# Mask and counts of a graph layer: shorter scores, whole count rows, inverse root by one power step

## The chip, the cores and the metric

The kernel runs on one core of a Trainium2 chip, written directly for its engines: TensorE (PE), VectorE (DVE), ScalarE (ACT), GpSimd (POOL) and SyncE (SP, which issues the DMAs). The metric is device time of one execution in microseconds. Three runs of the kernel before gave 895.45, 896.74 and 894.08 us, median 895.45.

## The reference

x is (64, 128, 1024), adj is a 128x128 weight, gumbel (1024*1024, 2), bias (128). In short:

```python
h = max(layernorm(x, axis=-1), 0)                 # per (batch, row) over 1024 nodes
xp = transpose(h, (2, 0, 1)); x_avg = xp.mean(axis=1)
x_norm = x_avg / max(norm(x_avg), 1e-12)
sim = (x_norm @ x_norm.T + 1) * 0.5
A = (sim + gumbel0 > 1 - sim + gumbel1)           # 1024 x 1024, not symmetric
nmask = clip(clip(A + A.T, 0, 1) + eye, 0, 1)
common = nmask @ nmask.T                          # counts
W = A * where(valid, common / max_common * common, 0)   # valid: linked and common > 1
deg = W.sum(axis=0); dinv = deg ** -0.5 (0 where deg is 0)
out = x + transpose((dinv W dinv).T applied to xp @ adj) + bias
```

The factor 1/max_common falls out between W and the two dinv.

## The kernel before

A node's row block is 128 nodes; there are NB = 8 of them, and T = 128 is the partition axis of an x tile (128x1024, 512 KB). The program has these stages. Each engine runs its own list in the order written; semaphores are the only link between lists.

First pass, 16 groups of 4 tiles, a loop of 4 groups at a time. SP loads tiles into 16 slots (`xring` and `region_a`), each as soon as ScalarE has read the tile 16 before (`h_made`). VectorE: `tile_moments` (two `bn_stats`, lines 634 and 635), `variance` (lines 642 and 645, signal `ve_made`), and between them `keep_rn` (line 651), which saves scale and shift of a group two back, and the reciprocal of the root (line 710). ScalarE: `root` (line 443), four `normalise` (line 439) per group into a ring of 8 `h1` tiles, and `keep_xw` (line 448). GpSimd: `newton` (lines 390 to 400), six steps of 4 elements which make the inverse root and the shift (signal `rstd_made`, for which ScalarE waits), and `add` (line 408) of tiles k = 0 and 1 of every group into `pool_sum`. TensorE adds tiles k = 2 and 3 with a unit matrix into the PSUM tile `sum_ps` (line 1043), and makes eight cached products with the weight (`make_xw`, line 1031).

Join: VectorE adds the two sums to `x_sum` (line 740); squares, norms over partitions (1064), root, a refinement on columns (`refine`), `diag_n` and its row by TensorE (1072), and `x_nrm` (761). VectorE also prepares parts of pass 2's operands there (`low_plain`, lines 733 and 729).

Cosines, `SIM_PIECES`: TensorE multiplies a row block of `x_nrm` with all of it (1108) into `big[i % 2]`; ScalarE makes `sim_h` = (c+1)/2 (495) and `one_m` = 1 - sim_h (500), VectorE `score0` (778), GpSimd `score1` (428), VectorE compares them to the mask `adj_m` (787). Gumbel blocks (1 MB each) go through a ring of six buffers. TensorE sums mask and turned mask (`own_rows` 1080, `turned` 1084, `own_node` 1088) into `sym_ps`, ScalarE (506) and VectorE (793) turn that into `nm_m`.

Counts, `PIECES`: TensorE computes the row block from the diagonal rightwards only (1156); the part left of it is turned from earlier rows, which VectorE keeps in `c16` (808), by matmuls with the unit matrix (1163). ScalarE squares (517), VectorE masks the diagonal (820) and multiplies with the mask (823), ScalarE makes the fp16 high part (511), GpSimd (433), and VectorE for the last block (799), the low part, and `degree` (1138) sums both over partitions with a column of ones. Then ScalarE's root (527), VectorE's column steps (831 to 834), `diag_d` (839), its row `r_ps` by TensorE (1178), and `to_b` (852), the scaled matrix as operands `tt` of pass 2.

Pass 2: 32 pairs of batch entries; TensorE multiplies (1217 for the first two, 1198 and 1189 later), VectorE drains to `gout`, SP stores.

Of the kernel before, what the change touches and what calls it, by code (L numbers as in the profile page):

```python
# [6 lines left out]
def bass_preln_graph_layer(  # L7
# [41 lines left out]
    G_RING = 6  # L49
# [4 lines left out]
    C_DOWN = 1.0 / 8  # L54
    A_ONE = C_DOWN ** 2
# [11 lines left out]
    PIECES = [(i, 0, N) for i in range(NB - 1)] + [(NB - 1, 0, HALF), (NB - 1, HALF, N)]  # L67
# [4 lines left out]
    with ctx:  # L72
# [3 lines left out]
        def sem(name):  # L76
# [25 lines left out]
        gum = [goutf[:, 0:2 * N], goutf[:, 2 * N:4 * N], nm_f[:, 2 * N:4 * N], xring_f[:, 0:2 * N],  # L102
               xring_f[:, 2 * N:4 * N], nm_f[:, 0:2 * N]]
        sim_h = [region_a[:, s, :] for s in (0, 1)]
        one_m = [region_a[:, s, :] for s in (2, 3)]
        score0 = [region_a[:, s, :] for s in (4, 5)]
        score1 = [region_a[:, s, :] for s in (6, 7)]
# [4 lines left out]
        c16 = xring[:, 4:8, :].rearrange("p a n -> p (a n)").bitcast(fp16).rearrange(  # L112
            "p (a n) -> p a n", n=N)
        a_hi = adj_m
        a_lo = goutf.bitcast(fp16).rearrange("p (a n) -> p a n", n=N)
        diag_d = gout[:, 2, :]
        t_spare = xring[:, 6:8, :].rearrange("p a n -> p (a n)").rearrange("p (j n) -> p j n", n=HALF)
        region_f = region_a[:, :, :].rearrange("p a n -> p (a n)")
# [28 lines left out]
        threes = sb("threes", [P, 4])  # L147
# [5 lines left out]
        rnorm = sb("rnorm", [P, NB])  # L153
        dinv = sb("dinv", [P, NB])
# [9 lines left out]
        deg_ps = xwp[0][:, 0:NB]  # L164
# [16 lines left out]
        g_loaded = [sem(f"g_loaded{s}") for s in range(G_RING)]  # L181
# [5 lines left out]
        sd_made = sem("sd_made")  # L187
        y0_made = sem("y0_made")
        rstd_made = sem("rstd_made")
        h_made = sem("h_made")  # L190
# [12 lines left out]
        simh_made = sem("simh_made")  # L203
        onem_made = sem("onem_made")
        score0_made = sem("score0_made")
        score1_made = sem("score1_made")
# [1108 lines left out]
```

## Time and profile before

| | us |
|---|---|
| median of 3 runs | 895.45 |
| profiled execution, its own time | 894.29 |
| span of its trace | 892.5 |
| granted TensorE clock, mean | 0.963 |
| first pass, to the last `ve` | 108.66 |
| `x_sum` begins | 122.69 |
| first cosine / last compare | 131.36 / 170.70 |
| counts begin / last degree | 178.42 / 214.80 |
| first matmul of pass 2 | 224.79 |

Times are counted from the start of the span. In an order of time a row gives start, duration, engine, line, operation, output<-inputs and how many instructions were merged; the time from start to start can be shorter than a duration, since an engine begins an instruction before the last has fully ended.

### The profile page before, as it was taken

The page shows a single profiled execution, that of the slowest core. Times are in us where ns is not written, and L with a number is a line of the kernel's source. Part 1 is how long each engine was busy: PE and PEld are TensorE (multiplying, and loading weights), DVE is VectorE, ACT ScalarE, POOL GpSimd, SP SyncE. Part 2 cuts the span into 40 slices and gives each one's busy share as a digit, 9 for nine tenths or more (in the row PEclk, how much of TensorE's full clock was granted, in tenths as well). Part 3 has the DMA queues.
Part 4 walks back from the last instruction along what each step waited for, and adds up shares of the span by engine and source line. Part 5 has one row for each costly group of instructions (what it writes and reads, how often), then busy time and mean ns, then how long its engine had stood idle before and what let it go on. Part 6 is the DMA issues. An engine that isn't in the chain of part 4 may idle for free.

```text
span 892.5 us, 13744 instructions
## 1 busy us (share of the span) xinstructions
PE 808.2 (91%) x4734; PEld 420.6 (47%) x4734; DVE 665.6 (75%) x995; ACT 473.4 (53%) x533; POOL 140.4 (16%) x157
## 2 busy tenths in 40 slices
PE   1878776583999999999999999999999999999998
PEld 0434342343444455555555555555555555555553
DVE  7999979888997667666666677677677676666763
ACT  3778846244443655555555555555555555555550
POOL 3889837434000000000000000000000000000000
PEclk9988989695899999999999999999999999999999
DMA  9999812201043232222222222323322222222112
GB/s 355 407 322 329 332 48 94 95 1 48 0 142 139 105 121 109 95 94 94 94 94 94 94 94 97 115 107 115 122 102 94 94 94 94 94 94 95 48 60 82
DMA packets 29115, 109.48 MB, mean 123 GB/s; under 512 B 3360, under 2 KB 3488, under 8 KB 28064
## 3 DMA queue, kind: packets, MB, share of 16 engines
q1 hardware_dynamic: 29088, 109.13, 32.6%
q8 instruction: 16, 0.26, 0.1%
q14 instruction: 11, 0.09, 0.0%
HBM read 75.56 MB, written 33.55 MB: 122 GB/s over the span
## 4 chain that ended last, share of the span: by engine, by line
PE 76%; DVE 9%; POOL 7%; issue 5%; ACT 2%; DMA 1%; POOLq 0%; SPq 0%; DVEq 0%; ACTq 0%
PE psum L1198 60%; PE psum L1189 8%; PE psum L1217 5%; POOL tt L408 5%; DVE tt L787 2%; DVE region_a L823 2%; PE psum L1156 1%; DVE stats L634 1%; DVE stats L635 1%; DVE region_a L820 1%; ACT tt L439 1%; DMA xring<-in_x_dram 1%; DVE region_a L778 1%; PE psum L1178 0%; PE psum L1084 0%
## 5 line engine op out<-in xcount | busy, mean ns | idle before, releaser
L1198 PE MATMUL psum<-tt,aop 128*128 128x512 f16 x1260 | 279.1, 379 | 0.5 <-DVE gout L930 0.5
L1198 PE MATMUL psum<-tt,region_a 128*128 128x512 f16 x1260 | 279.1, 379 | 0.4 <-DVE gout L930 0.4
L1198 PEld LDWEIGHTS psum<-tt,aop 128*128 128x128 f16 x1260 | 122.1, 98 | 142.8 <-issue 1.0
L1198 PEld LDWEIGHTS psum<-tt,region_a 128*128 128x128 f16 x1260 | 122.0, 98 | 142.7 <-issue 0.9
L939 DVE SCALAR_TENSOR_TENSOR gout<-psum,w_back,gout 128x512 f32<-128x512 f32 x90 | 67.4, 749 | 64.8 <-PE psum L1198 64.8
L930 DVE SCALAR_TENSOR_TENSOR gout<-psum,w_back,xring 128x512 f32<-128x512 f32 x120 | 89.4, 746 | 23.9 <-PE psum L1198 22.7
L602 ACT ACTIVATE s<-psum 128x512 f32<-128x512 f32 x28 | 16.7, 597 | 152.9 <-PE psum L1189 152.9
L947 DVE TENSOR_TENSOR region_a<-region_a 128x1024 f16<-128x1024 f32 x56 | 68.6, 1225 | 33.0 <-ACT region_a L593 33.0
L1043 PE MATMUL psum<-tt,ident 128*128 128x512 f32 x128 | 68.9, 690 | 25.8 <-ACT tt L439 25.8
L1189 PEld LDWEIGHTS psum<-w,region_a 128*128 128x128 f16 x1344 | 79.7, 98 | 13.4 <-issue 0.5
L1189 PE MATMUL psum<-w,region_a 128*128 128x128 f16 x1344 | 84.2, 219 | 0.0
L408 POOL TENSOR_TENSOR tt<-tt 128x1024 f32<-128x1024 f32 x32 | 76.2, 2382 | 2.9 <-ACT tt L439 1.4
L559 ACT ACTIVATE region_a<-s 128x512 f16<-128x512 f32 x60 | 37.8, 630 | 68.3 <-DVE s L995 27.9
L532 ACT ACTIVATE xring<-xring,bias_c 128x1024 f32<-128x1024 f32 x64 | 69.6, 1136 | 0.0
L589 ACT ACTIVATE region_a<-xring,rn_pair 128x1024 f32<-128x1024 f32 x56 | 68.8, 1228 | 0.0
L593 ACT ACTIVATE region_a<-xring,rn_pair 128x1024 f16<-128x1024 f32 x56 | 68.8, 1228 | 0.0
L559 ACT ACTIVATE aop<-s 128x512 f16<-128x512 f32 x60 | 37.7, 630 | 57.4 <-DVE s L995 25.9
L1043 PEld LDWEIGHTS psum<-tt,ident 128*128 128x128 f32 x128 | 27.1, 222 | 62.3 <-ACT tt L439 32.9
L984 DVE TENSOR_TENSOR s<-psum,s 128x512 f32<-128x512 f32 x28 | 19.4, 691 | 36.2 <-ACT s L602 36.2
L439 ACT ACTIVATE tt<-xring,rn 128x1024 f32<-128x1024 f32 x32 | 37.9, 1230 | 9.4 <-POOL rn L400 9.4
L847 DVE TENSOR_TENSOR aop<-s,aop 128x512 f16<-128x512 f32 x60 | 41.1, 687 | 2.2 <-ACT aop L559 1.0
L847 DVE TENSOR_TENSOR region_a<-s,region_a 128x512 f16<-128x512 f32 x60 | 41.2, 687 | 1.7 <-ACT region_a L559 0.5
(150 smaller groups left out, 807.0 us busy)
## 6 DMA issues: line engine op xcount, KB each, us to landing
xring<-in_x_dram SPq DMA_DIRECT2D x96, 512.0 KB, 4.7
out_dram<-gout SPq DMA_DIRECT2D x64, 512.0 KB, 2.6
region_a<-in_x_dram SPq DMA_DIRECT2D x32, 512.0 KB, 6.4
gout<-in_L_gnn_gumbel_dram SPq DMA_DIRECT2D x4, 1024.0 KB, 6.4
tt<-in_L_gnn_gumbel_dram SPq DMA_DIRECT2D x2, 1024.0 KB, 8.2
xring<-in_L_gnn_gumbel_dram SPq DMA_DIRECT2D x2, 1024.0 KB, 12.0
gout<-in_adj_dram SPq DMA_DIRECT2D x1, 64.0 KB, 4.9
bias_c<-in_L_gnn_bias_dram SPq DMA_DIRECT2D x1, 0.5 KB, 16.0
```

Source lines behind the costliest of these rows:

```text
L408: nc.gpsimd.tensor_tensor(pool_sum, pool_sum, h1[(4 * u + k) % 8], ALU.add).then_inc(pool_added, 1)
L532: nc.scalar.activation(x_of(u, e), x_of(u, e), ACT.Identity, bias=bias_c[:, 0:1]).then_inc(xb_made, 1)
L559: nc.scalar.activation(out, src, ACT.Copy).then_inc(a_hi_made, 1)
L589: nc.scalar.activation(h32[e], x_of(u, e), ACT.Relu, bias=rn_pair[:, par, 2 * e + 1:2 * e + 2], scale=rn_pair[:, par, 2 * e:2 * e + 1])
L593: nc.scalar.activation(h16[e][:, 0, :], x_of(u, e), ACT.Relu, bias=rn_pair[:, par, 2 * e + 1:2 * e + 2], scale=rn_pair[:, par, 2 * e:2 * e ...
L847: nc.vector.tensor_tensor(out, src, hi, ALU.subtract).then_inc(a_lo_made, 1)
L930: nc.vector.scalar_tensor_tensor(out=dst, in0=bank, scalar=w_back[:, 0:1], in1=x_of(u, e)[:, c * HALF:(c + 1) * HALF], op0=ALU.mult, op1=A ...
L939: nc.vector.scalar_tensor_tensor(out=dst, in0=bank, scalar=w_back[:, 0:1], in1=dst, op0=ALU.mult, op1=ALU.add).then_inc(drained, 1)
L947: nc.vector.tensor_tensor(h16[e][:, 1, :], h32[e], h16[e][:, 0, :], ALU.subtract).then_inc(h_lo, 1)
L1043: mm = nc.tensor.matmul(sum_ps[:, c:c + HALF], ident[:, :], h_tile[:, c:c + HALF], start=(first and u == 0 and k == 2), stop=(last and u = ...
L1189: mm = nc.tensor.matmul(xwp[e][:, j * P:(j + 1) * P], h16[e][:, a, j * P:(j + 1) * P], w16[:, b, :], start=((a, b) == pairs[0]), stop=((a, ...
L1198: mm = nc.tensor.matmul(bank, a[:, j * P:(j + 1) * P], tt[:, t, part, j, :], start=(opens and j == 0 and a is hi and part == 0), stop=(j = ...
```

## The change

First pass: the six-step `newton` on GpSimd, ScalarE's `root` and VectorE's reciprocal are replaced by `spread` on GpSimd (power of -0.5, product, negation), directly on `ve`. `keep_rn` moves from VectorE to ScalarE. GpSimd adds 6 of 16 tiles instead of 8 (`POOL_ADDS`), TensorE 10. `variance` waits for `rstd_made` of three groups back. A root on a column of ones is put ahead of ScalarE's loop.

Cosines: for each gumbel block VectorE makes `less` = gumbel1 - gumbel0, in place, and one compare of the cosine in PSUM with `less` replaces both scores: c > g1 - g0 is the same condition. All 8 gumbel blocks have their own place (three in `region_a`), loaded as the tiles there are read. `low_plain(0)` moves into the cosine loop, its high parts to ScalarE. TensorE's waits on `simh_made` become waits on `adj_made`.

Counts: every row block is computed whole, 16 matmuls of 512 columns, in three PSUM tiles (`row_ps`); `c16`, the turning and `PIECES` are gone. VectorE multiplies the counts in PSUM with the mask into fp16 `m16` and masks its diagonal block; ScalarE squares `m16` into `a_m`. The degrees are the diagonal of M^T M: `degree` multiplies each 128x128 block of `m16` with itself into `gram_ps`, accumulating over row blocks; VectorE then takes the diagonal with the unit matrix and two reduces, and ScalarE's root follows. High and low parts of A on ScalarE, GpSimd and VectorE are gone. SP's loads 4 and 5 wait for `rrow_done`.

```diff
+        gum = ([goutf[:, 0:2 * N], goutf[:, 2 * N:4 * N], nm_f[:, 2 * N:4 * N], xring_f[:, 0:2 * N],
+                xring_f[:, 2 * N:4 * N]] + [region_f[:, 2 * N * s:2 * N * (s + 1)] for s in range(3)])
+        less = [g[:, 0:N] for g in gum]
...
+        POOL_ADDS = ((0, 0), (1, 0), (1, 1), (2, 0), (3, 0), (3, 1))
+        PE_ADDS = tuple((u, k) for u in range(4) for k in range(4) if (u, k) not in POOL_ADDS)
...
+            for i in range(5, NB):
+                for s in range(8 + 2 * (i - 5), 10 + 2 * (i - 5)):
+                    sp.wait_ge(h_made, 4 * GROUPS - 15 + s)
                 load_gumbel(i)
...
-            sp.wait_ge(common_done, len(PIECES))
+            sp.wait_ge(rrow_done, 1)
...
+            def spread(q, count, signal, base):
+                pool.wait_ge(ve_made, count)
                 r, m = rn[:, q, 0, :], rn[:, q, 1, :]
-                nc.gpsimd.tensor_tensor(t, y, y, ALU.mult).then_inc(pool_step, 1)
+                nc.gpsimd.tensor_tensor(r, ve4[:, q, :], minus_half[:, :], ALU.pow).then_inc(pool_step, 1)
                 pool.wait_ge(pool_step, base + 1)
-                nc.gpsimd.tensor_tensor(t, t, v, ALU.mult).then_inc(pool_step, 1)
+                nc.gpsimd.tensor_tensor(m, mv[:, q, :, 0], r, ALU.mult).then_inc(pool_step, 1)
                 pool.wait_ge(pool_step, base + 2)
-                nc.gpsimd.tensor_tensor(t, threes[:, :], t, ALU.subtract).then_inc(pool_step, 1)
-                pool.wait_ge(pool_step, base + 3)
-                nc.gpsimd.tensor_tensor(r, y, t, ALU.mult).then_inc(pool_step, 1)
-                pool.wait_ge(pool_step, base + 4)
-                nc.gpsimd.tensor_tensor(m, mv[:, q, :, 0], r, ALU.mult).then_inc(pool_step, 1)
-                pool.wait_ge(pool_step, base + 5)
                 nc.gpsimd.tensor_tensor(m, zeros[:, :], m, ALU.subtract).then_inc(signal, 1)
...
+                    spread(u % 2, it * 4 + (u + 1), rstd_made, it * 8 + (base1 + 2 * u))
+                    if u == 2:
+                        add(it, 1, 1)
+                    elif u == 0 and not first:
+                        add(it - 1, 3, 1)
                     add(it, u, 0)
...
+                            before = ((u + 2) % 4, k)
+                            whole = it if u >= 2 else it - 1
+                            if before in POOL_ADDS:
+                                act.wait_ge(pool_added, whole * 6 + (POOL_ADDS.index(before) + 2))
                             else:
-                                act.wait_ge(h_used, g * 2 + (k - 5))
+                                act.wait_ge(h_used, whole * 10 + (PE_ADDS.index(before) + 1))
+                            if k == 3 and u % 2:
                                 act.wait_ge(xw_done, it * 2 + u // 2)
-                        if k == 2 and not (last and u == 3):
-                            act.wait_ge(ve_made, g + 2)
-                            root((u + 1) % 2, sd_made)
                         normalise(x1[4 * u + k], h1[(4 * u + k) % 8], u % 2, k, h_made)
+                    nc.scalar.activation(kept_rn(g), rn[:, u % 2, :, :].rearrange("p a k -> p (a k)"),
+                                         ACT.Copy).then_inc(rn_saved, 1)
...
+            for i in range(NB):
+                act.wait_ge(m_made, i + 1)
+                nc.scalar.activation(a_m[:, i, :], m16[:, i, :], ACT.Square).then_inc(a_made, 1)
...
+                if not (isinstance(n, int) and n < 3):
+                    dve.wait_ge(rstd_made, n - 2)
...
-                    if not (first and u == 1):
-                        keep_rn(g - 2, u % 2)
-                    dve.wait_ge(sd_made, g + 1)
-                    nc.vector.reciprocal(y0[:, u % 2, :], sd[:, u % 2, :]).then_inc(y0_made, 1)
...
+            def make_less(i):
+                dve.wait_ge(g_loaded[i], 16)
+                nc.vector.tensor_tensor(less[i], gum[i][:, 1:2 * N:2], gum[i][:, 0:2 * N:2],
+                                        ALU.subtract).then_inc(less_made, 1)
+            for i in range(4):
+                make_less(i)
+            dve.wait_ge(h_used, GROUPS // 4 * 10)
+            dve.wait_ge(pool_added, GROUPS // 4 * 6 + 1)
             for h in range(2):
                 nc.vector.tensor_tensor(halves(x_sum)[h], halves(sum_ps)[h], halves(pool_sum)[h],
                                         ALU.add).then_inc(xsum_made, 1)
+            make_less(4)
...
+                dve.wait_ge(sim_done, p + 1)
+                dve.wait_ge(less_made, i + 1)
+                nc.vector.tensor_tensor(adj_m[:, i, c0:c1], big[i % 2][:, c0:c1], less[i][:, c0:c1],
                                         ALU.is_gt).then_inc(adj_made, 1)
+                if 1 <= p <= 3:
+                    make_less(p + 4)
+                if 5 <= p <= 6:
+                    low_plain(0, p - 5)
...
+            for i in range(NB):
                 dve.wait_ge(common_done, i + 1)
-                nc.vector.tensor_copy(c16[:, i, (i + 1) * P:N], big[i % 2][:, (i + 1) * P:N]).then_inc(c16_made, 1)
-            keep_common(0)
-            for p, (i, c0, c1) in enumerate(PIECES):
-                if i + 1 < NB - 1:
-                    keep_common(i + 1)
-                dve.wait_ge(sq_common, p + 1)
-                if c0 <= i * P < c1:
-                    on_diag = a_m[:, i, i * P:(i + 1) * P]
-                    nc.vector.scalar_tensor_tensor(out=on_diag, in0=on_diag, scalar=A_ONE, in1=on_diag,
-                                                   op0=ALU.is_gt, op1=ALU.mult).then_inc(more_than_one, 1)
-                    dve.wait_ge(more_than_one, i + 1)
-                nc.vector.tensor_tensor(a_m[:, i, c0:c1], a_m[:, i, c0:c1], adj_m[:, i, c0:c1],
-                                        ALU.mult).then_inc(a_made, 1)
-            low_a(NB - 1)
-            low_a(NB)
+                nc.vector.tensor_tensor(m16[:, i, :], row_ps[i % 3], adj_m[:, i, :], ALU.mult).then_inc(m_kept, 1)
+                m_self = m16[:, i, i * P:(i + 1) * P]
+                dve.wait_ge(m_kept, i + 1)
+                nc.vector.scalar_tensor_tensor(out=m_self, in0=m_self, scalar=1.0, in1=m_self,
+                                               op0=ALU.is_gt, op1=ALU.mult).then_inc(m_made, 1)
+            dve.wait_ge(deg_done, 1)
+            for h in range(2):
+                nc.vector.tensor_tensor(halves(on_diag)[h].rearrange("p (j n) -> p j n", n=P),
+                                        halves(gram_ps)[h].rearrange("p (j n) -> p j n", n=P),
+                                        ident[:, :].rearrange("p (a n) -> p a n", a=1).broadcast_to([P, 4, P]),
+                                        ALU.mult).then_inc(ondiag_made, 1)
+            for h in range(2):
+                dve.wait_ge(ondiag_made, h + 1)
+                nc.vector.tensor_reduce(deg[:, 4 * h:4 * h + 4], halves(on_diag)[h].rearrange("p (j n) -> p j n", n=P),
+                                        AX.X, ALU.add).then_inc(deg_made, 1)
...
-            pe.wait_ge(simh_made, sim_upto(NB - 1))
+            pe.wait_ge(adj_made, sim_upto(NB - 1))
...
+            def degree(i):
+                pe.wait_ge(m_made, i + 1)
+                for j in range(NB):
+                    m = m16[:, i, j * P:(j + 1) * P]
+                    mm = nc.tensor.matmul(gram_ps[:, j * P:(j + 1) * P], m, m, start=(i == 0 and j * P % HALF == 0),
+                                          stop=(i == NB - 1), skip_group_check=True)
                 return mm
-            for i, c0, c1 in PIECES:
-                dst = big[i % 2]
-                banks = range(c0, c1, HALF)
-                if i >= 2:
-                    pe.wait_ge(sq_common, i - 1)
+            for i in range(NB):
+                if i >= 3:
+                    pe.wait_ge(m_made, i - 2)
                 for kb in range(NB):
                     if i == 0:
                         pe.wait_ge(nm_odd if kb % 2 else nm_even, kb // 2 + 1)
-                    for c in banks:
-                        left = max(c, i * P)
-                        if left < c + HALF:
-                            mm = nc.tensor.matmul(dst[:, left:c + HALF], nm_m[:, kb, i * P:(i + 1) * P],
-                                                  nm_m[:, kb, left:c + HALF], start=(kb == 0), stop=(kb == NB - 1),
-                                                  skip_group_check=True)
-                if i >= 1:
-                    pe.wait_ge(c16_made, i)
-                for j in range(c0 // P, min(i, c1 // P)):
-                    mm = nc.tensor.matmul(dst[:, j * P:(j + 1) * P], c16[:, j, i * P:(i + 1) * P], ident16[:, :],
-                                          start=(j * P % HALF == 0 and i * P >= (j + 4) * P), stop=True,
-                                          skip_group_check=True)
+                    for c in range(0, N, HALF):
+                        mm = nc.tensor.matmul(row_ps[i % 3][:, c:c + HALF], nm_m[:, kb, i * P:(i + 1) * P],
+                                              nm_m[:, kb, c:c + HALF], start=(kb == 0), stop=(kb == NB - 1),
+                                              skip_group_check=True)
                 mm.then_inc(common_done, 1)
-                if i >= 4 and c0 == 0:
+                if i >= 4:
                     degree(i - 4)
-            degree(NB - 4)
-            degree(NB - 3)
-            degree(NB - 2)
-            degree(NB - 1)
-            degree(NB).then_inc(deg_done, 1)
+            for i in range(NB - 4, NB):
+                mm = degree(i)
+            mm.then_inc(deg_done, 1)
```

## Rows read from the trace of the kernel before

**Rows 1.** Busy time by stage: start:end, length, busy us per engine, PEclk, DMA share, GB/s.
```profile
17.70:108.66 90.96, 71.36 (x222) 36.60 (x223) 89.57 (x226) 73.26 (x76) 80.18 (x112) 0.92 0.97 361
108.66:122.69 14.03, 9.40 (x20) 3.76 (x19) 12.39 (x8) 8.02 (x8) 11.09 (x10) 0.88 0.01 5
122.69:131.36 8.67, 7.18 (x49) 7.07 (x49) 4.84 (x19) 3.28 (x6) 0.00 (x0) 0.80 0.10 19
131.36:170.70 39.34, 22.57 (x75) 9.56 (x75) 37.50 (x26) 18.09 (x22) 26.56 (x10) 0.87 0.35 130
170.70:178.42 7.72, 6.83 (x50) 4.69 (x48) 3.61 (x4) 3.69 (x4) 0.00 (x0) 0.56 0.01 2
178.42:214.80 36.38, 23.11 (x255) 14.54 (x252) 33.00 (x29) 16.45 (x19) 16.71 (x7) 0.82 0.08 30
...
224.79:892.50 667.71, 662.90 (x4056) 340.52 (x4056) 465.55 (x628) 342.38 (x392) 0.00 (x0) 1.00 0.26 96
```

**Rows 2.** Order of time, VectorE, first pass: start, duration, engine, line, what.
```profile
23.29 0.69 DVE L634 BATCH_NORM_STATS2 stats<-region_a 128x6 f32<-128x512 f32 x1
...
24.49 1.20 DVE L651 COPY rn_kept<-rn 128x8 f32<-128x8 f32 x1
25.60 0.17 DVE L710 RECIPROCAL y<-sd 128x4 f32<-128x4 f32 x1
...
108.49 0.17 DVE L645 TENSOR_SCALAR ve<-mv 128x4 f32<-128x4 f32 x1
```

**Rows 3.** Order of time, all engines, end of the first pass.
```profile
106.08 4.80 POOL L408 TENSOR_TENSOR tt<-tt 128x1024 f32<-128x1024 f32 x2
...
108.57 2.34 DVE L651 COPY rn_kept<-rn 128x8 f32<-128x8 f32 x1
...
112.17 0.20 POOL L398 TENSOR_TENSOR rn<-mv,rn 128x4 f32<-128x4 f32 x1
...
112.45 0.20 POOL L400 TENSOR_TENSOR rn<-zeros,rn 128x4 f32<-128x4 f32 x1
112.61 7.94 POOL L408 TENSOR_TENSOR tt<-tt 128x1024 f32<-128x1024 f32 x3
```

**Rows 4.** Order of time, TensorE and ScalarE, end of the first pass.
```profile
103.61 3.70 PE L1043 MATMUL psum<-tt,ident 128*128 128x512 f32 x8 [2.87 <-ACT tt L439]
...
107.14 1.95 PE L1031 MATMUL psum<-w_s,tt 128*128 128x128 f32 x16
...
111.13 1.00 ACT L448 ACTIVATE cache<-psum 128x1024 f32<-128x1024 f32 x1
...
112.69 4.64 ACT L439 ACTIVATE tt<-region_a,rn 128x1024 f32<-128x1024 f32 x4 [0.56 <-POOL rn L400]
```

**Rows 5.** Busy time of the stretch 10 to 20 us.
```profile
10.00:20.00 10.00, 1.35 (x2) 0.68 (x3) 9.72 (x35) 4.84 (x6) 4.14 (x10) 1.00 1.03 414
```

**Rows 6.** Order of time, all engines, cosines.
```profile
146.19 1.23 DVE L778 TENSOR_TENSOR region_a<-region_a,xring 128x1024 f32<-128x1024 f32 x1
146.23 3.43 POOL L428 TENSOR_TENSOR region_a<-region_a,xring 128x1024 f32<-128x1024 f32 x1 [1.25 <-ACT region_a L500]
...
146.73 3.63 PE L1108 MATMUL psum<-xring 128*128 128x512 f32 x4
147.34 3.41 DVE L787 TENSOR_TENSOR tt<-region_a 128x1024 f16<-128x1024 f32 x1
...
150.92 1.94 PE L1108 MATMUL psum<-xring 128*128 128x512 f32 x4
```

**Rows 7.** Order of time, TensorE and VectorE, end of the mask.
```profile
177.92 0.61 PE L1084 MATMUL psum<-ident,tt 128*128 128x128 f16 x8
...
178.62 1.22 DVE L793 TENSOR_SCALAR tt<-psum 128x1024 f16<-128x1024 f32 x1 [1.47 <-PE psum L1088]
```

**Rows 8.** Order of time, TensorE and VectorE, counts.
```profile
178.42 6.64 PE L1156 MATMUL psum<-tt 128*128 128x512 f16 x32
...
186.03 0.28 DVE L820 SCALAR_TENSOR_TENSOR region_a<-region_a 128x128 f32<-128x128 f32 x1
```

**Rows 9.** Order of time, TensorE, row of r.
```profile
216.93 3.78 PE L1178 MATMUL psum<-gout,ones 128*128 128x128 f32 x16 [2.04 <-DVE gout L839]
```

More of the change, by code:

```diff
@@ L101, in bass_preln_graph_layer @@
         goutf = gout[:, :, :].rearrange("p a n -> p (a n)")
[L102 to L107, printed above, removed]
+        region_f = region_a[:, :, :].rearrange("p a n -> p (a n)")
+        gum = ([goutf[:, 0:2 * N], goutf[:, 2 * N:4 * N], nm_f[:, 2 * N:4 * N], xring_f[:, 0:2 * N],
+                xring_f[:, 2 * N:4 * N]] + [region_f[:, 2 * N * s:2 * N * (s + 1)] for s in range(3)])
+        less = [g[:, 0:N] for g in gum]
         x_sum = xring[:, 4, :]
@@ L153, in bass_preln_graph_layer @@
         rnorm = sb("rnorm", [P, NB])
+        deg = sb("deg", [P, NB])
         dinv = sb("dinv", [P, NB])
@@ L180, in bass_preln_graph_layer @@
         x_loaded = [sem(f"x_loaded{s}") for s in range(16)]
-        g_loaded = [sem(f"g_loaded{s}") for s in range(G_RING)]
+        g_loaded = [sem(f"g_loaded{s}") for s in range(NB)]
         dve_step = sem("dve_step")
@@ L411, in pass1 @@
                 for u in range(4):
-                    newton(u % 2, y0_made, it * 4 + (u + 1), rstd_made, it * 20 + (base1 + 5 * u))
-                    if not (first and u == 0):
-                        add(*((it, u - 1) if u else (it - 1, 3)), 1)
+                    spread(u % 2, it * 4 + (u + 1), rstd_made, it * 8 + (base1 + 2 * u))
[3 more added lines that the diff above has]
+                        add(it - 1, 3, 1)
                     add(it, u, 0)
@@ L440, in normalise @@
                                      scale=rn[:, q, 0, k:k + 1]).then_inc(signal, 1)
-            def root(q, signal):
-                nc.scalar.activation(sd[:, q, :], ve4[:, q, :], ACT.Sqrt).then_inc(signal, 1)
             def keep_xw(c, u):
@@ L484, in _, with high_op, sums @@
             keep_xw(CACHED - 1, 3)
[L485 to L501 removed]
+            def high_op(out, src):
+                nc.scalar.activation(out, src, ACT.Copy).then_inc(a_hi_made, 1)
+            def sums(n, par):
+                for i, s in ((OP_S1, s_1), (OP_S2, s_2), (OP_S4, s_4), (OP_S3, s_3)):
+                    act.wait_ge(s_made, 4 * n + (i - 7))
+                    high_op(op_rest(par, i, 0), s)
+            act.wait_ge(xw_kept, 4)
+            for p in range(2):
+                if p:
+                    act.wait_ge(a_lo_made, 6)
+                for e in range(2):
+                    nc.scalar.activation(op_plain(p, e, 0), kept_xw(2 * p + e), ACT.Copy).then_inc(a_hi_made, 5 if e else 1)
             for i in range(0, NB, 2):
@@ L555, in _ @@
             high_t(3, T_3, quarter(0, 1))
-            def high_op(out, src):
-                nc.scalar.activation(out, src, ACT.Copy).then_inc(a_hi_made, 1)
-            def sums(n, par):
-                for i, s in ((OP_S1, s_1), (OP_S2, s_2), (OP_S4, s_4), (OP_S3, s_3)):
-                    act.wait_ge(s_made, 4 * n + (i - 7))
-                    high_op(op_rest(par, i, 0), s)
             def next_kept(n, high_t4):
@@ L1038, in pass1 @@
                     g = it * 4 + u
-                    for k in (2, 3):
+                    for k in range(4):
+                        if (u, k) in POOL_ADDS:
+                            continue
                         h_tile = h1[(4 * u + k) % 8]
@@ L1043, in pass1 @@
                             mm = nc.tensor.matmul(sum_ps[:, c:c + HALF], ident[:, :], h_tile[:, c:c + HALF],
-                                                  start=(first and u == 0 and k == 2),
+                                                  start=(first and u == 0 and k == 1),
                                                   stop=(last and u == 3 and k == 3), skip_group_check=True)
```

169 lines of the change are left out of this document (31 added, 138 removed).

## The prediction

> **What bounds the kernel now.** I read the table of stages first [rows 1]. From 224.79 us on, TensorE is busy 662.90 of 667.71 us at granted clock 1.00: pass 2 is a TensorE wall, and the change touches nothing in it. All that can move lies in the 224.79 us ahead of it, in four stages: the first pass over x (to 108.66, its last `ve`), the join of the sums (to 122.69), the cosines (131.36 to 170.70) and the counts (178.42 to 214.80), with short chains between. In none of them is TensorE the limit (busy share 0.57 to 0.78); VectorE is busy 89.57 of 90.96, 37.50 of 39.34 and 33.00 of 36.38 us. So I then read VectorE's order of time.
>
> In the first pass one group of four tiles takes 6.50 us (17.70 to 108.66 is 14 groups). VectorE has eight `bn_stats` (two of them take 1.20 from 23.29 to 24.49, so 0.60 each), the aggregate and `ve`, and, between two `bn_stats`, the copy `keep_rn` of 8 elements, 1.20 us long, and a reciprocal of 0.17 [rows 2]. Eight elements don't need 1.2 us: the copy lasts until GpSimd's two adds end (106.08 + 4.80 = 110.88, the copy from 108.57 to 110.91) [rows 3]. The two engines pace each other, because GpSimd's next Newton chain needs the reciprocal behind the copy. In the cosines the same thing is plainer: `score0` takes 1.23 us alone, but `score1` on GpSimd and `adj` on VectorE, both of two SBUF tensors and begun within about a microsecond of each other, show 3.43 and 3.41 [rows 6]. They run one after the other: 1.2 + 2.2.
>
> **First pass.** Removed on VectorE: `keep_rn` (24.49 to 25.60: 1.11 on the path) and the reciprocal (0.09 up to the next `bn_stats`). 6.50 - 1.20 = 5.30 us a group. The other engines are near it. ScalarE: four `normalise` take 4.64 with the last one's tail, 4.55 start to start; every second group a copy of 1.00; plus the new copy of 8 elements, an estimate of 0.15 by VectorE's 0.17 for 4: 5.2 [rows 2, 4]. TensorE: 10 adds per 16 tiles instead of 8; two adds (eight instructions) take 3.70, so 1.72 each; with two `make_xw` of 1.95 this is (17.2 + 3.9)/4 = 5.3, at the full clock [rows 4]. DMA: 2.10 MB a group at the 414 GB/s of the stretch 10 to 20 us is 5.07 [rows 5]. GpSimd: 1.5 adds of 2.36 are 3.5, and `spread` is three small steps for Newton's six; two of them cost 0.28 each start to start (112.17, 112.45) [rows 3]. The third is `pow`, which the trace doesn't show. Bounds: the 128x4 step of 0.20 us from below, the longest GpSimd instruction of this pass, 2.4 us, from above, and far beyond if it works element by element. I take 0.5, being nearest to the row with the same shape; up to 1.3 it costs nothing, as GpSimd has 5.4 - 3.5 - 0.6. The new wait in `variance` is for `rstd_made` of three groups back; all of VectorE's list stands behind it, but `spread` is less than one group late, so it ends no idle time. Four engines within 3% of each other will stumble over one another: I take 5.45. Ahead of 17.70 a root and a reciprocal go, two small steps like the 0.17 above, 0.4 with their signals. `ve` of the last group: 17.3 + 14 x 5.45 = 93.6 (before 108.66).
>
> **Join.** Before, `x_sum` began 14.0 us behind the last `ve`: 2.3 of `keep_rn` behind GpSimd, 1.8 to the end of Newton (112.65), 4.6 of ScalarE beside GpSimd's last three adds, which take 7.94 [rows 3, 4]. Now `spread` 1.1, ScalarE 4.6, two adds 4.8 of which one hides: 8.8 in all if nothing disturbs. Something does: four `make_less` stand ahead of `x_sum` on VectorE, each a two-tensor SBUF operation of 1.2, just when GpSimd does `spread` and its last adds. By [rows 6] they alternate, so the three steps of `spread` each wait for one: 1.2 + 0.5 + 1.2 + 0.2 + 1.2 + 0.2 = 4.5 to `rstd` instead of 1.1; then 4.6 of ScalarE, 1.7 of TensorE, 0.4 of signals: 11.2. `x_sum` at 104.8 (before 122.69): -17.9. The eight gumbel blocks (8.39 MB) behind 33.6 MB of x need 101 us at 414 GB/s; the fourth lands near 93, the last near 103. The moved loads are hidden unless the rate is lower.
> A rule of the Trainium skill, GPSIMD Engine Reference, section Key points, says that GpSimd shares its SBUF interfaces with VectorE and they contend when VectorE has two SBUF inputs. By that rule the join is 11.2 as summed and not 8.8, and the cosines, now with no GpSimd work and one PSUM input in `adj`, are free of it; the pair in [rows 6] agrees with it.
> From `x_sum` to the first cosine: 8.67 as before; VectorE is busy 4.84 of it, so `make_less(4)` fits its wait for the norms [rows 1]. The cosines begin at 113.5.
>
> **Cosines.** Per row two ScalarE steps, two sums and a compare become one compare out of PSUM. TensorE needs 1.72 a row at full clock (four instructions in 1.94 with tail [rows 6]). VectorE: eight rows of compare at 1.25 (`nm` reads 1024 columns of PSUM in 1.22 [rows 7]), three `make_less` at 1.17, two `low_plain` at 1.17, 15.9, plus a start of 1.3: 17.4 with two short stalls on the double buffer, against 39.3: -21.9. If the PSUM compare were as slow as 1.5, +2.
> Added wait: TensorE's rows 2 and 3 of `sym` use the cosines' banks, and now wait for the last compare, not for a ScalarE copy. Behind it stand two `own_rows` (two 512-column matmuls each, 0.9 in all by the 0.216 below), 22 `turned` at 0.61/8 = 0.076 [rows 7], 1.7, and four `own_node`, 0.3: 3.0 with the signal to `sym_done` instead of 1.0. `low_plain(1)` hides in that. Rows 4 to 7 then go at 1.1, not 1.8, as TensorE comes from busy stretches. The counts then begin 8.8 behind the last compare (before 7.7): +1.1.
>
> **Counts.** Before, a row waits on ScalarE's square, on c16 and on the mask, and shares SBUF with GpSimd's low parts. Now TensorE computes all 8 x 16 matmuls of 512 columns; 32 records of two rows (one of them with a short half) take 6.64 [rows 8], so 0.216 each: 27.7. VectorE per row: 1.25 + 0.28 (the diagonal, [rows 8]) + 0.1, ScalarE one square of the same width, both inside the 3.46 of a row, three banks deep. `degree` is 8 turned-size matmuls, 0.6; three of them end before row 7 does, one more behind it, then VectorE's 1.65, then the last 0.6: 27.7 + 1.8 + 1.65 + 0.6 + 0.15 = 31.9, against 36.4: -4.5.
> **Degrees.** New between `deg_done` and the root: two masked PSUM reads of 512, half of 1.22 and a fixed part, 0.68, and two reduces. The trace has no such reduce: 0.60 is the pass over 512 columns in `bn_stats`, 1.2 twice that; I take 0.63. 2.7 in all (1.9 to 3.9). The old chain then stands: root, column steps, diag, row of `r` (3.78 at the half clock, as TensorE idles ahead of it), `to_b`, first product [rows 9]: 0. The x loads 4 and 5 go out at `rrow_done`; their bias step stands behind a whole pair of pass 2, over 40 us later, so nothing waits; behind that wait on SP stand only loads 5 to 7.
>
> **Sum.** -17.9 - 21.9 + 1.1 - 4.5 + 2.7 = -40.5. Pass 2 begins at 184.3. The profiled execution took 894.29 us in all (span 892.5), so 853.8; the median is 1.2 above it: 855 us.
>
> **Rivals.**
> (a) The first pass keeps its pace. For it: the DMA share reads 0.97 already at the pass's 361 GB/s [rows 1], and a `pow` of 2.4 us would hold GpSimd at 3.5 + 0.6 + 2.4 = 6.5 a group. Against: 414 GB/s at 10 to 20 us with the same transfers, and GpSimd's short rows. 14 x 1.05 = 14.7 less gain: 870 us.
> (b) TensorE stays at half clock in the cosines. Now the stage shows 0.87, with a row of 3.63 beside one of 1.94 [rows 6]. Eight rows at 3.4 and the `sym` work between them are 29 us, not 17.4: 867 us. Against: TensorE would be busy some 15 of 17 us. The Trainium skill, TensorE: Matmul & The Clock Gate, Part 1, has the throttled state as the default that activity releases; by that (b) is bound to stretches with long idling, and the full clock after busy stretches in [rows 4, 6] agrees.
> (c) The other side: `pow` is slow code. Each group then costs 4.1 + p on GpSimd, which alone delivers `rstd`. It decides above p = 4.2: then 14 x (8.3 - 5.45) = 40 eats the whole sum. At p = 5 the kernel takes 855 + 14 x 3.65 + 4.5 = 911 us. For: `pow` isn't one of the operations in the rows; against: an operand of only 4 elements per partition.
> (d) Everything overlaps better: pass at 5.30, join 8.8, `r` at full clock: -2.1 - 2.4 - 1.9: 848 us, and down to 845.
>
> **How the numbers follow.** Forecast 0.68 (848 to 862), (a) 0.12, (b) 0.07, (c) 0.06, (d) 0.07. The range 846 to 871 holds the forecast, (a), (b) and half of (d), some 0.85 less mis-sized terms. A change under 0.3% can't be told from none here; 852 to 871 is 3 to 5% faster. Faster 0.93, same 0.01, slower 0.06 (case c).
>
> **What would show it.** The time between last `ve` rows: 5.4 to 5.5 a group; the new `pow` row under 1.3 us; `x_sum` some 11 us behind the last `ve`, with `make_less` or `spread` stretched to twice its length; compares 1.25 us and 17 to 18 us for the cosines at clock 1.00; 3.46 us per count row with TensorE busy throughout; about 4.9 us between the last `degree` and the row of `r`. I am wrong if the group stays above 6 us, if the cosines take over 22, or if pass 2 gets longer.

## The result, and the profile after

The changed kernel takes 857.95 us (median of 4 runs, 857.88 to 858.33) against 895.19 us (median of 4 as well): a ratio of 0.9584, 95% interval 0.9567 to 0.9600. The profiled execution has a span of 856.2 us. The forecast was 855 us. It comes out near by errors of opposite sign that cancel in part, and one of them is large: the pace of the first pass. That they cancel is luck.

The same table of stages as in [rows 1], of the changed kernel; start:end and length, then busy us of PE, PEld, DVE, ACT, POOL, then granted clock, DMA share, GB/s:

```profile
17.05:101.50 84.45, 75.43 (x255) 38.98 (x254) 82.30 (x198) 72.20 (x79) 69.31 (x63) 1.00 1.00 393
101.50:112.30 10.80, 7.61 (x18) 2.84 (x16) 4.55 (x4) 5.61 (x6) 7.93 (x5) 1.00 0.76 285
112.30:120.90 8.60, 7.10 (x49) 7.13 (x50) 5.98 (x19) 4.17 (x6) 0.00 (x0) 0.80 0.01 2
120.90:137.40 16.50, 15.71 (x48) 6.68 (x46) 16.20 (x22) 2.15 (x3) 0.00 (x0) 1.00 0.36 118
137.40:145.33 7.93, 6.57 (x75) 4.67 (x76) 5.90 (x6) 3.90 (x4) 0.00 (x0) 1.00 0.06 21
145.33:176.72 31.39, 31.39 (x195) 16.11 (x192) 13.35 (x17) 8.12 (x9) 0.00 (x0) 1.00 0.00 1
176.72:188.72 12.00, 3.34 (x17) 3.08 (x17) 9.38 (x26) 4.82 (x6) 0.00 (x0) 0.85 0.25 88
188.72:856.20 667.48, 662.64 (x4056) 340.43 (x4056) 465.62 (x628) 342.46 (x392) 0.00 (x0) 1.00 0.26 96
```

| stage | before | forecast | after | after - forecast |
|---|---|---|---|---|
| a group of the first pass | 6.50 | 5.45 | 6.03 | +0.58 |
| last `ve` | 108.66 | 93.6 | 101.50 | +7.9 |
| join, to `x_sum` | 14.03 | 11.2 | 10.80 | -0.4 |
| to the first cosine | 8.67 | 8.67 | 8.60 | -0.1 |
| cosines | 39.34 | 17.4 | 16.50 | -0.9 |
| mask | 7.72 | 8.8 | 7.93 | -0.9 |
| counts | 36.38 | 31.9 | 31.39 | -0.5 |
| last degree to pass 2 | 9.99 | 12.7 | 12.00 | -0.7 |
| pass 2 begins | 224.79 | 184.3 | 188.72 | +4.4 |
| pass 2 | 667.71 | 667.7 | 667.48 | -0.2 |

The whole gain lies ahead of pass 2, 36.1 us of it in the profile; the cosines give 22.8, the first pass and the join 10.4, the counts with their degrees 3.0. In the table, "last `ve`" and "pass 2 begins" are points in time, the others durations.

What went otherwise is the pace of the first pass. VectorE, GpSimd and ScalarE over two groups, in order of time (start, duration, engine, line, what; idle time ahead and who ended it in brackets):

```profile
72.66 4.82 POOL L387 TENSOR_TENSOR tt<-tt 128x1024 f32<-128x1024 f32 x2
...
75.96 0.30 DVE L586 BATCH_NORM_AGGREGATE mv<-stats 128x2 f32<-128x12 f32 x3
...
76.29 1.21 DVE L589 TENSOR_SCALAR ve<-mv 128x4 f32<-128x4 f32 x1
...
77.58 1.02 POOL L375 TENSOR_TENSOR rn<-ve,minus_half 128x4 f32<-128x4 f32 x1
...
79.27 4.64 ACT L408 ACTIVATE tt<-region_a,rn 128x1024 f32<-128x1024 f32 x4 [0.80 <-POOL rn L379]
...
80.66 2.36 POOL L387 TENSOR_TENSOR tt<-tt 128x1024 f32<-128x1024 f32 x1 [1.51 <-ACT tt L408]
...
82.75 0.30 DVE L589 TENSOR_SCALAR ve<-mv 128x4 f32<-128x4 f32 x1
```

GpSimd's chain closes on itself. In the group with two adds it spends 1.5 on `spread` and 4.8 on the adds (72.66 to 77.48); in the group with one it spends 1.5 on `spread`, idles 1.51 for ScalarE's first tile, and adds for 2.36. Together this is 12.0 us for two groups, though its busy time is only 69.31 of 84.45. VectorE's `ve`, 0.17 us by itself, is held until the adds end: 76.29 + 1.21 = 77.50. The chain of waits from 70 to 90 us (start, length, what) says the same; GpSimd's adds, line 387, have 49.7% of it:

```profile
72.67 1.46 POOL tt L387
74.12 0.95 issue
75.11 2.36 POOL tt L387
77.48 0.07 issue
77.58 1.02 POOL rn L375
```

### The profile page after: what moved, and what is told of

It reads as the page before. It is cut to its first block, busy times and chain, and to the rows that moved or that the text cites. A ratio compares the mean times of both kernels' runs of the same rounds, so it can differ in the third digit from the quotient of the medians.

```text
span 856.2 us, 13465 instructions
## 1 busy us (share of the span) xinstructions
PE 812.7 (95%) x4706; PEld 421.2 (49%) x4706; DVE 615.3 (72%) x953; ACT 449.3 (52%) x506; POOL 83.3 (10%) x84
## 4 chain that ended last, share of the span: by engine, by line
PE 82%; POOL 6%; DVE 5%; issue 4%; ACT 2%; DMA 1%; POOLq 0%; SPq 0%; ACTq 0%; DVEq 0%
PE psum L1101 62%; PE psum L1092 9%; PE psum L1120 5%; POOL tt L387 3%; PE psum L1069 3%; POOL rn L375 2%; ACT tt L408 1%; DVE stats L576 1%; DVE stats L577 1%; DMA xring<-in_x_dram 1%; DVE tt L711 1%; PE psum L962 0%; PE psum L1058 0%; PE psum L1081 0%; PE psum L991 0%
## 5 line engine op out<-in xcount | busy, mean ns | idle before, releaser
L962 PE MATMUL psum<-tt,ident 128*128 128x512 f32 x160 | 73.6, 608 | 13.0 <-ACT tt L408 13.0
L387 POOL TENSOR_TENSOR tt<-tt 128x1024 f32<-128x1024 f32 x24 | 56.7, 2363 | 13.7 <-ACT tt L408 13.0
L962 PEld LDWEIGHTS psum<-tt,ident 128*128 128x128 f32 x160 | 29.7, 194 | 51.3 <-issue 30.5
L408 ACT ACTIVATE tt<-xring,rn 128x1024 f32<-128x1024 f32 x32 | 37.1, 1230 | 16.5 <-POOL rn L379 16.5
## 6 DMA issues: line engine op xcount, KB each, us to landing
tt<-in_L_gnn_gumbel_dram SPq DMA_DIRECT2D x1, 1024.0 KB, 11.9
```

What stands on the lines that cost most here:

```text
L387: nc.gpsimd.tensor_tensor(pool_sum, pool_sum, h1[(4 * u + k) % 8], ALU.add).then_inc(pool_added, 1)
L962: mm = nc.tensor.matmul(sum_ps[:, c:c + HALF], ident[:, :], h_tile[:, c:c + HALF], start=(first and u == 0 and k == 1), stop=(last and u = ...
```

## Experiments: what sets the pace of the first pass

Theory T is the one just read: GpSimd's chain sets the pace, with the idle place and the uneven adds. Times below are medians; the kernel before ran beside each on the same chip, and the changed kernel was run again beside the first three experiments.

> The changed kernel itself, beside the experiments on the same chip, as their base. Both theories: 858 us, first pass 6.03 us a group, x_sum about 112.3.

Measured: 860.25 us (857.69 to 866.98 over four runs), ratio 0.963 (0.9581 to 0.9678); the profiled one took 857.69. Group 6.04 us, `x_sum` at 112.14. So two executions of four were 5 and 9 us slower than the others; the run that fills TensorE's idle places comes back to that. Medians that lie 3 us apart do not tell two kernels apart here, and what follows rests on the traces where the medians are that close.

**The power step out.**

```diff
-tensor_tensor(r, ve4[:, q, :], minus_half[:, :], ALU.pow)
+tensor_tensor(r, ve4[:, q, :], minus_half[:, :], ALU.mult)
```

> The power step of spread is a product of the same shape (scale and mask are then other values; the instruction counts stay). Theory T (GpSimd's own chain of spread, the wait for ScalarE's first tile and three adds per two groups sets 12.0 us per two groups): the 1.02 us step becomes 0.20, so the group with two adds goes from 6.5 to 5.7 and the one with one add down to VectorE's 5.4; 11.1 per two groups, -6 us in the pass, about 852 us. Rival D (DMA at 410 GB/s, or TensorE's 5.3 at the full clock plus signals, is the limit): within 1 us of 858.

Scale and mask then have other values; the instructions stay. Measured: 855.16 us (853.12 to 859.23), 5.1 below the changed kernel, with intervals that overlap. The trace shows it: last `ve` at 95.10, 6.3 earlier, group 5.61. Rival D falls: DMA and TensorE let the pass go faster than 6.03. `x_sum` is 4.7 us earlier (107.45), not 6.3: the last adds took 5.25 us for 3.70.

**Adds in halves, first try.** At u = 1 and 3 the second tile's first half is added behind the whole add; the other half ahead of the whole add of the next group.

> GpSimd's six adds per 16 tiles stay, but the second tiles are added in two halves of 512 columns, one half in each group, so each group has 1.5 adds. Theory T: every group is 1.53 + 3.8 + 0.1 = 5.4 on GpSimd, VectorE's ve is no longer due inside an add, and the pace is VectorE's own 5.4: 14 x 0.6 = 8 us less, about 850 us. Rival U (only the total of GpSimd's work counts, not its spread over the groups; two more instructions cost 0.2 each): same or 1 us slower. Rival D (DMA or TensorE sets the pace): within 1 us of 858.

Measured: 861.08 us, no gain, last `ve` 1.5 us later (102.87), and `ve` still held (76.93, 1.52 us). Two groups take 12.3 us:

```profile
72.97 1.01 POOL L375 TENSOR_TENSOR rn<-ve,minus_half 128x4 f32<-128x4 f32 x1
...
74.48 1.27 POOL L390 TENSOR_TENSOR tt<-tt 128x512 f32<-128x512 f32 x1
76.05 2.36 POOL L390 TENSOR_TENSOR tt<-tt 128x1024 f32<-128x1024 f32 x1 [0.30 <-ACT tt L413]
...
81.53 3.78 POOL L390 TENSOR_TENSOR tt<-tt 128x1024 f32<-128x1024 f32 x2 [1.43 <-ACT tt L413]
85.27 1.01 POOL L375 TENSOR_TENSOR rn<-ve,minus_half 128x4 f32<-128x4 f32 x1
```

The expectation failed, for a reason within T that it had left out: a half moved from behind the idle place to the group that has the idle place (1.43) makes that group 6.8 us long. Balance of work does nothing while the wait stays in one of the two groups.

**No `ve`.** The addition of 1e-5 and the instruction go; `pow` reads the variance.

> VectorE's 4-element ve is left out, and with it the added 1e-5; the power step reads the variance itself. Nothing of VectorE's first pass then touches what GpSimd's adds hold. Theory T (GpSimd's chain paces, the stretched ve of 1.1 to 1.4 us only shows that VectorE waits for it): 11.8 instead of 12.0 per two groups and 0.3 of latency, -2 us, 856. Rival L (VectorE is the pace, and what it loses is the stretched ve): 0.17 + 0.5 us less a group, 14 x 0.6 = -8 us, 850.

Measured: 859.99 us. VectorE now runs free and ends its statistics at 90.8 us, 10 us earlier than before the edit, and that gains little: GpSimd's `pow` rows still stand 11.7 us apart for two groups, 0.3 less than with `ve`, and `x_sum` comes at 112.94.

```profile
64.31 1.02 POOL L375 TENSOR_TENSOR rn<-mv,minus_half 128x4 f32<-128x4 f32 x1
...
76.03 1.02 POOL L375 TENSOR_TENSOR rn<-mv,minus_half 128x4 f32<-128x4 f32 x1
...
87.79 1.02 POOL L375 TENSOR_TENSOR rn<-mv,minus_half 128x4 f32<-128x4 f32 x1
```

Rival L falls: the held `ve` was in the main a sign of the wait, not its cost. The 2 us that T expected are there in the pass and lost again behind it: `make_less` now meets `spread` of two groups, and the last adds took 5.40 us for 3.70.

**Adds one group behind, in halves.** The new order of GpSimd's adds, in short; its three last adds then stand behind the loop, ScalarE's and VectorE's waits count accordingly, and `spread` waits for `rn_saved` of two groups back.

```diff
 spread(u)
-if u == 2: add(it, 1, 1)
-if u == 0: add(it - 1, 3, 1)
-add(it, u, 0)
+u == 0: add(it - 1, 3, 0); add(it - 1, 3, 1, half 0)
+u == 1: add(it - 1, 3, 1, half 1); add(it, 0, 0)
+u == 2: add(it, 1, 0); add(it, 1, 1, half 0)
+u == 3: add(it, 1, 1, half 1); add(it, 2, 0)
```

> GpSimd's adds run one group behind, so none waits for ScalarE's first tile, and the second tiles are added in two halves: every group holds one whole and one half add. Theory T (GpSimd's chain sets the pace, in the group with one add by its 1.5 us wait for ScalarE's first tile, which the halves alone left standing): 1.53 + 3.75 + 0.1 = 5.4 in each group, VectorE's 5.4 beside it, so 5.5 instead of 6.03: last ve 7 us earlier, median 7 us below the changed kernel, about 851. Rival D (DMA at 410 GB/s or TensorE sets the pace from below 6.0): last ve no more than 2 us earlier.

Measured: 856.85 us (853.59 to 857.51), ratio 0.9553 (0.9532 to 0.9575), against the 851 expected; by the median it is not told apart from the changed kernel. The pass, though, does what T says. All `ve` rows show 0.17, the last ends at 94.94, a group takes 5.55 us, and GpSimd waits for VectorE, not the other way:

```profile
67.13 1.02 POOL L377 TENSOR_TENSOR rn<-ve,minus_half 128x4 f32<-128x4 f32 x1 [0.17 <-DVE ve L603]
...
68.67 3.74 POOL L392 TENSOR_TENSOR tt<-tt 128x1024 f32<-128x1024 f32 x2
72.54 1.02 POOL L377 TENSOR_TENSOR rn<-ve,minus_half 128x4 f32<-128x4 f32 x1
...
74.07 3.73 POOL L392 TENSOR_TENSOR tt<-tt 128x512 f32<-128x512 f32 x2
```

But of 6.6 us won by the last `ve`, `x_sum` keeps 2.7 (109.58 for 112.30). The join grew from 10.8 to 14.6: GpSimd enters it with five adds for two (98.34, 9.98 us, with waiting), ScalarE's second tile waits 0.96 for the first of them, and TensorE, idle 3.51 us for ScalarE, does its last adds at the half clock:

```profile
98.34 9.98 POOL L392 TENSOR_TENSOR tt<-tt 128x512 f32<-128x512 f32 x5
...
103.05 6.50 PE L976 MATMUL psum<-tt,ident 128*128 128x512 f32 x8 [3.51 <-ACT tt L422]
```

The same eight instructions took 3.70 in [rows 4].

## Experiments: the parts, by undoing them

**First pass of the kernel before** in the changed kernel: Newton, root, reciprocal, `keep_rn` on VectorE, 8 and 8 adds.

> The changed kernel with the first pass of the kernel before (six-step Newton, root, reciprocal, save of scale and shift on VectorE, 8 and 8 adds). By the traces the last ve goes from 101.5 back to 108.7 and the join from 10.8 to 14 or, with four make_less among GpSimd's adds, more: +10 to +12 us, 868 to 870. Rival: the first pass's gain is hidden, since the gumbel blocks come late anyway: under +5.

Measured: 872.18 us, ratio 0.9743 (0.9726 to 0.9761): 14.2 above the changed kernel's 857.95, 11.9 above its second measurement. The last `ve` ends at 109.04 (108.66 in the kernel before), `x_sum` begins at 124.16. The gain of the first pass is real and not hidden behind the gumbel loads.

**Counts and degrees of the kernel before** in the changed kernel.

> The changed kernel with the counts and degrees of the kernel before (row blocks from the diagonal rightwards, the rest turned, high and low parts, sums over a column of ones). By the traces: counts 31.4 become 36.4 and the link from the last degree to the row of r 4.6 becomes 2.1, so +2.5 us: 860.5. Rival P (whole rows also keep TensorE at the full clock, which the old form loses, in counts and row of r): +4 or more. Rival Z (the counts part gained nothing, as its own new chain eats it): within 1 us.

Measured: 862.91 us, ratio 0.9654 (0.9622 to 0.9685), 2.7 above the second measurement of the changed kernel, with intervals that overlap. The traces give it more cleanly: from the first count to pass 2 46.2 us (145.67 to 191.84), for the changed kernel's 43.4 (145.33 to 188.72) and 43.8 in its second measurement. Its counts stage:

```profile
145.67:182.10 36.43, 23.47 (x255) 14.85 (x252) 30.74 (x27) 16.25 (x19) 16.69 (x7) 0.79 0.08 30
```

TensorE is busy 23.5 of 36.4 us at clock 0.79 there, and 31.39 of 31.39 at 1.00 in the changed kernel: it does 8 us more work in 5 us less time. That the new form also keeps the clock is inside the 5; the row of r hardly profited (3.60 us here, 3.34 there). Rival P is not wholly out, however: pass 2 took 668.66 us behind the old counts, 668.08 and 667.48 in the changed kernel's two traces, with the granted clock of its first 28 us at 0.90, 0.92 and 0.94. With that the new form is worth 2.9 to 4.0 us, and these traces do not say how much of the part in pass 2 is chance.

## Experiments: join and cosines

**`make_less` behind the last `rstd`.** Added ahead of the first `make_less`: a wait for the last `rstd_made`.

> The four make_less ahead of x_sum wait for the last rstd. Theory of the join (VectorE's and GpSimd's two-input SBUF operations alternate, so spread takes 3.4 instead of 1.5): rstd 1.9 earlier, but GpSimd's last two adds now meet make_less and take up to 2.4 longer; x_sum 0 to 1.9 earlier, 856 to 858. Rival (no such alternation, the stretch has another cause): x_sum later by the held-up make_less, +1 or more.

Measured: 860.91 us. `pow` is back at 1.02 and `rstd` comes 1.65 us behind `ve`, where the changed kernel needs 3.47 (101.50 to 104.97, with `pow` at 1.94), so the alternation in `spread` was real. It came back at the other end, as the expectation allowed: `make_less` 3.37 and 3.36 us beside GpSimd's 6.46 for two adds, and `x_sum` (112.51) right behind the last of them.

```profile
102.03 1.02 POOL L375 TENSOR_TENSOR rn<-ve,minus_half 128x4 f32<-128x4 f32 x1
...
105.04 6.46 POOL L387 TENSOR_TENSOR tt<-tt 128x1024 f32<-128x1024 f32 x2 [1.43 <-ACT tt L408]
105.92 3.37 DVE L659 TENSOR_TENSOR tt<-tt 128x1024 f32<-128x1024 f32 x1
```

The join is 0.2 us shorter, but the median is not below: the norms (3.55 us) and `make_xw` (3.76) then ran at the half clock, where the changed kernel's second profile shows 1.92 and 2.03.

**Three `make_less` to VectorE's idle time ahead of `x_sum`**, two of them out of the cosine loop, one from behind `x_sum`:

```diff
-for i in range(4): make_less(i)
+for i in range(7): make_less(i)
 ... x_sum ...
-make_less(4)
-if 1 <= p <= 3: make_less(p + 4)
+if p == 3: make_less(7)
```

> make_less 4, 5 and 6 go ahead of x_sum, where VectorE idles 6.3 us; in the cosine loop only number 7 is left. Theory B (the prediction's: VectorE bounds the cosines with 15.9 us of work): 2.3 us less in the cosines, 855.7. Theory C (TensorE bounds them, busy 15.71 of 16.50 us): at most 0.8 less, 857 or more.

Measured: 861.45 us. The cosines take 16.57 us, with 2 us less of VectorE work in them:

```profile
125.23:141.80 16.57, 15.73 (x48) 6.70 (x46) 14.25 (x20) 2.29 (x3) 0.00 (x0) 1.00 0.33 126
```

The same stage of the changed kernel, second measurement:

```profile
119.61:136.10 16.49, 15.65 (x47) 6.84 (x46) 16.25 (x22) 2.80 (x3) 0.00 (x0) 1.00 0.36 115
```

Theory C holds: TensorE bounds the cosines. The profile is later by its join, where the last adds ran at the half clock. First the changed kernel's row, then the one here, with the same idle time ahead:

```profile
108.56 3.70 PE L962 MATMUL psum<-tt,ident 128*128 128x512 f32 x8 [3.16 <-ACT tt L408]
```

```profile
108.29 6.71 PE L961 MATMUL psum<-tt,ident 128*128 128x512 f32 x8 [3.17 <-ACT tt L408]
```

**Filling TensorE's idle places** with products whose result nothing reads, in short:

```diff
+def fill(dst, n): n times matmul(dst, ident, ident)
+ahead of the last group's adds: 8; ahead of the norms: 4
+behind the last degree: 18; behind the row of r: 15
```

> TensorE gets small products with the unit matrix, whose result nothing reads, in four of its idle places: ahead of the last group's adds, ahead of the norms, behind the last degree and behind the row of r. Theory K (after idling some 3 us TensorE runs its next work at the half clock, now here, now there, and that is what the join, the row of r and the start of pass 2 lose and why executions differ): last adds 3.70 us, norms 1.92, make_xw 2.0, row of r about 1.9 instead of 3.3 to 3.8, first products of pass 2 at 0.216 each from the start; 3 to 5 us less, 854, and executions within 1 us of each other. Rival (the clock has no part in it): 858 to 861 as before, or later by what the fill delays.

Measured: 856.79 us (856.31 to 860.75), ratio 0.9575 (0.9554 to 0.9597); not told apart from the changed kernel by its median. Half of theory K holds. Behind the counts the fill works; order of time of TensorE (line 1089 is the row of r, line 1129 the first product of pass 2):

```profile
181.95 2.05 PE L1089 MATMUL psum<-xring,ones 128*128 128x128 f32 x16 [0.51 <-DVE xring L756]
...
188.09 20.88 PE L1129 MATMUL psum<-tt,aop 128*128 128x512 f16 x96 [0.73 <-ACT tt L494]
```

The same two in the changed kernel:

```profile
181.30 3.34 PE L1081 MATMUL psum<-xring,ones 128*128 128x128 f32 x16 [4.58 <-DVE xring L756]
188.72 22.51 PE L1120 MATMUL psum<-tt,aop 128*128 128x512 f16 x96 [4.08 <-ACT tt L494]
```

From the first count to pass 2 it is 42.1 us (145.98 to 188.09) for 43.4, the full clock in the row of r. Of the 1.6 us that the first 96 products of pass 2 gain, pass 2 as a whole keeps 0.5 (667.01 for 667.48): up to 320 us TensorE then waits 2.1 us for VectorE's `gout`, where it waited 0.9 in the changed kernel. In the join the fill did not hold the clock: `make_xw` took 2.85 us and the row of norms 2.80. One execution of five was again 4 us slower. So the half clock is shown where it was taken away, 1.8 us in all. That it also makes the executions differ is not shown. The means of the granted clock point that way: in the second measurement of the changed kernel the executions of 857.69 and 857.85 us had 0.991, those of 862.65 and 866.98 had 0.988 and 0.986. But the size does not fit: 0.005 less over 865 us is some 9 us more at the half clock, by which TensorE loses at most half of that, 4 to 5 us (an estimate), for 9 us measured. The rest, some half of it, has a cause that stays open.

**Both edits together**, adds behind and fill.

> Both edits at once: adds one group behind in halves, and the small products in TensorE's idle places. If T and K hold and are independent: 7 + 4 us less, 847 us. If the quicker first pass only moves the join's idle time onto another engine: no better than the first of the two alone.

Measured: 852.96 us (852.55 to 854.15), ratio 0.9525 (0.9510 to 0.9539), 5.0 us below the changed kernel and clear of its interval; the fastest version here, though 6 us short of what was expected. The last `ve` is at 94.93, `x_sum` at 108.44: the join takes 13.5, since GpSimd's five adds stay. The last adds are back at 3.70, but TensorE then idles 2.20 and the norms run at 3.57 us:

```profile
103.06 3.70 PE L982 MATMUL psum<-tt,ident 128*128 128x512 f32 x8 [1.75 <-ACT tt L422]
...
109.85 3.57 PE L1004 MATMUL psum<-ones,xring 128*128 128x1 f32 x16 [2.20 <-ACT xring L461]
```

## Why the prediction was near, step by step

**First pass: the step that failed.** The prediction named its own sign of being wrong, a group above 6 us, and the group took 6.03. The forecast priced GpSimd by its mean, 3.5 + 0.6 + p a group, took p = 0.5 and called everything up to 1.3 free. `pow` measured 1.02, inside the bounds, and was not free: without it the group took 5.61. The term that was mis-sized is the group, 5.45 for 6.03: the two groups of a pair hold one and two adds, the one with one add has an idle place of 1.5 us for ScalarE's first tile, and a sum over both hides it. Both were to be seen ahead of time in the order of GpSimd's list in the diff. With the adds made even and moved behind (5.55 a group, last `ve` at 94.94) the forecast's 93.6 is nearly reached, so the rest of that step was near: VectorE's shortest groups there take 5.41 (61.47 to 66.88) where 5.30 was summed, and the forecast of 5.45 is 0.1 short. That `ve`, an instruction of 4 elements with one SBUF input, is held by GpSimd's adds was in no step either; by the run without it, it cost 0.3 us in two groups, and nothing of that was left at `x_sum`.

**Join.** 11.2 forecast, 10.8 measured. The alternation of `make_less` and `spread` is in the trace: `pow` 1.94 for 1.02, the last step 1.06 for 0.20, 3.5 us to `rstd` where 4.5 was forecast (the four-element steps met `make_less` twice, not three times in full).

```profile
101.58 1.94 POOL L375 TENSOR_TENSOR rn<-ve,minus_half 128x4 f32<-128x4 f32 x1
103.60 0.24 POOL L377 TENSOR_TENSOR rn<-mv,rn 128x4 f32<-128x4 f32 x1
...
103.91 1.06 POOL L379 TENSOR_TENSOR rn<-zeros,rn 128x4 f32<-128x4 f32 x1
```

This is the rule of GPSIMD Engine Reference, Key points, in the Trainium skill, that the two engines contend when VectorE has two SBUF inputs; the run with `make_less` moved agrees with it, as the loss moved along. The same sentence of the Trainium skill also names VectorE instructions in a 2-port perf mode, which the prediction left out; `ve` has one SBUF input and was held too, and in which mode it ran no trace here shows.

**x_sum to cosines.** 8.67 was right for the profiled execution by luck. The same instructions took 7.5 us in another execution of the same kernel, and 11.4 with `make_less` behind the last `rstd`. What differs is TensorE's level, 2.4 or 1.2 GHz: `make_xw` and the row of norms took 2.51 and 3.16 us in the profiled execution, 2.03 and 2.05 in the other, and 3.76 and 3.15, with norms of 3.55 for 1.92, in the last. The prediction did not see that this stretch is open to both.

**Cosines.** 17.4 forecast, 16.5 measured, but the bound was put on the wrong engine. Compare (1.22), `make_less` (1.22) and the full clock came as said; the engine that sets the 16.5 is TensorE, busy 15.71, and taking 2 us off VectorE gave nothing. The prediction had TensorE at some 15 of 17 us itself, under rival (b), and did not weigh it as the bound. Rival (b) fell here: clock 1.00.

**Mask.** 8.8 forecast, 7.9 measured. The added wait is there: 2 `own_rows` and 22 `turned` stand behind the last compare. From the start of the stage to the last `own_node` 2.6 us passed for the 3.0 forecast, and rows 4 to 7 then came 0.9 to 1.3 us apart.

**Counts and degrees.** 31.9 forecast, 31.39 measured, TensorE busy throughout; a row takes 3.45, `degree` 0.6. From the last degree to the row of r 4.6 for 4.9: two masked reads 1.29 together, two reduces 1.27 together, 0.64 each as taken. The price against the old form is confirmed by the run that restores it, 46.2 for 43.4.

**Rivals.** (a) half came true, not by DMA (the run without `pow` ran faster on the same DMA) but by GpSimd, 6.03 instead of 6.5. (c) fell, `pow` being 1.02. (d) fell in the pass and the join; its row of r at the full clock appeared only with the fill. Pass 2 did not change.

The errors add up: +7.9 from the pass, -3.5 from the six stages behind it, each forecast 0.1 to 0.9 too long, so +4.4 at the start of pass 2. The profiled execution took 857.96 us for 853.8; the median is only 3 us off because the 1.2 us that the forecast put between profile and median did not appear. The total was nearer than its largest term, and that was luck.

## What to carry to other kernels

For an engine whose work differs from one iteration to the next, add up the period along its own chain, waits included, and not its mean busy time: here 82% busy was the pace. To find out which of two coupled engines leads, take work off each alone; the one whose relief moves next to nothing follows. A gain inside a stage has to be followed through the join behind it: 6.6 us won by the last `ve` were 2.7 at `x_sum`, as the postponed adds, a tile that ScalarE had to wait for and a lower clock took the rest.

## What the runs showed of the hardware

GpSimd's power of 128x4 elements takes 1.02 us, five times the product of the same shape (0.20).

VectorE's `TENSOR_SCALAR` of 128x4 f32 with one SBUF input took up to 1.40 us, ending with GpSimd's two-input add, while `bn_stats` and the aggregate beside the same adds kept their 0.67 and 0.30 us. With no add running it takes 0.17, and so it does in the kernel before, where it falls between two adds (108.49 in [rows 2], the adds from 106.08 in [rows 3]).

TensorE runs the same norms in 1.92 or in 3.55 us, the same eight adds in 3.70 or 6.71. The idle time right ahead alone does not say which: 3.16 us of it stood ahead of adds at 3.70, 3.17 ahead of adds at 6.71, and 2.20 ahead of norms at 3.57. The level also changed between executions of one kernel: 2.05 and 3.16 us for the same row of norms. The 12 products put into the join did not settle it; the 33 behind the counts did.

With the adds moved behind, TensorE, VectorE and ScalarE were busy 69.9 to 72.7 us of 75.0 (20 to 95 us) and GpSimd 66.7, with 411 GB/s beside them, at 5.55 us a group.
